# A bias product contracted over 128 rows in place of 3, in a fused graph-attention and expert-layer kernel

## The chip, the cores and the metric

The kernel runs on one core of one Trainium2 chip. The metric is the device time of one execution in microseconds. The engines are TensorE (PE in the profile, with its weight loads as PEld), VectorE (DVE), ScalarE (ACT), GpSimd (POOL) and SyncE (SP), which issues most DMAs.

## The reference, cut to what matters

```python
x = x + gnn(layernorm(x), adj, Wq, Wk)          # x: 4096 x 128, adj: 4096 x 4096 int32
x = x + ffn(layernorm(x), Wg, bg, bias, W1, b1, W2, b2)

# gnn: att = softmax(where(adj > 0, cos(Wk f, Wq f), -9e15)); 0.5 * att @ f + 0.5 * f
# ffn: 8 experts, top 2 of them for each row
gate_logits = x_flat @ Wg + bg + bias
topk_vals, topk_idx = top_k(gate_logits, 2)
combine = (one_hot(topk_idx, 8) * softmax(topk_vals)[..., None]).sum(axis=1)
h = relu(einsum('td,edh->teh', x_flat, W1) + b1)     # hidden width 256
y = einsum('teh,ehd->ted', h, W2) + b2               # the second layer and its bias
out = einsum('ted,te->td', y, combine)
```

The change is about `+ b2` alone.

## The kernel before, in words

The 4096 rows are cut into 8 chunks of 512 rows, numbered c = 0 to 7. Each chunk takes 16 steps, numbered p; n = 16c + p counts the 128 steps of the main loop. In step n TensorE issues, in program order: the masked scores of step n + 2 (`scores`, lines 765 to 770), the first expert layer of one or two routed tiles (`hidden`, lines 863 to 865, into `ps_z`), the product of the exponentials with the features (`attend`, lines 828 to 833, into `ps_o`), the second expert layer of the tile or tiles of the step before (`project`, lines 875 to 883, into `ps_y`), and the transposes of the rows of a coming tile (`turn_rows`, line 844). ScalarE makes the exponentials (643, 645), the relu (665) and the copies of transposed rows (652). VectorE makes the low parts (`e_l`, line 1131; `h_l`, line 1140), the mask (1056) and copies `ps_y` out after up to four tiles (`evict`, line 1148). Numbers are carried as a high f16 part and a low bf16 part, so most products are three matmuls.

The expert layer runs behind the attention. When a group of chunks is done (chunks 0-1, 2-3, 4-5 and 6), each row is sent to its two experts: GpSimd scatters the rows to DRAM with indirect DMAs (line 558), SyncE loads them back as tiles of 128 rows that belong to one expert, and one tile (in the last chunk two) is worked on in a step. There are 84 such tiles: 23, 23, 23 and 15. Before a group's first tile the normalised rows of the next chunk go through GpSimd's power (line 526), VectorE (1207), TensorE's transposes (942), ScalarE (681) and VectorE (1215), and `hidden` waits for that where both fall in neighbouring steps, since they share the bank `ps_z`. GpSimd does the scatter and that power in one program order.

The last chunk, 7, is not routed. After step 128 all 8 experts are computed for it in 16 half steps (`dense_hidden`, lines 897 to 899; `dense_project`, lines 911 to 919), mixed with the last routed tiles.

The bias b2 is added by TensorE as the first matmul of each accumulation. b2 is split in three bf16 parts, laid as rows 0 to 2 of `b2_p`, and multiplied with `ones3`, which holds ones: the sum over three rows is b2. `project` does this once for a tile (line 875, 128 columns, 84 times); `dense_project` once for an expert (line 911, 512 columns, 8 times). All other matmuls around them contract over 128 rows.

`b2_p` is filled by three small DMAs that ScalarE issues at step 15. `ones3` is set by GpSimd at the start, with the other constants (lines 475 to 482); TensorE's first instruction waits for these (`k_ok`).

Of the kernel before, what the change touches and what calls it, by code (L numbers as in the profile page):

```python
# [7 lines left out]
BF16 = mybir.dt.bfloat16  # L8
I32 = mybir.dt.int32
ALU = mybir.AluOpType  # L10
# [3 lines left out]
P = 128  # L14
SUB = 4
# [9 lines left out]
LEAST = 1.2e-38  # L25


def gnn_moe_layer(nc, x, adj, Wq, Wk, Wg, bg, bias, W1, b1, W2, b2, out):
    N, D = x.shape
    E_N, _, F = W1.shape  # L30
    T = N // P
    CH = SUB * P
# [72 lines left out]
    def tiles(n):  # L105

        return at_step.get(n, [])
# [3 lines left out]
    def turned_at(n):  # L111

        return [m for m in range(M_T) if STEP_OF[m] - (1 if STEP_OF[m] <= C * S else 2) == n]
# [23 lines left out]
    with ExitStack() as ctx:  # L137
        def sb(name, shape, dt):
            return ctx.enter_context(nc.sbuf_tensor(name, shape, dt))
# [4 lines left out]
        def sem(name):  # L144
            return ctx.enter_context(nc.semaphore(name))


        base = sb("base", [P, T, D], F32)
# [24 lines left out]
        b1c = sb("b1c", [P, B], F32)  # L173
        b2_in = sb("b2_in", [E_N, 3, D], F32)
        b2_s = sb("b2_s", [E_N, 3, D], BF16)
        b2_p = sb("b2_p", [3, E_N, D], BF16)
        ones3 = sb("ones3", [3, P], BF16)
        ident = sb("ident", [P, P], F32)
        ident_h = sb("ident_h", [P, P], F16)
        ident_b = sb("ident_b", [P, P], BF16)  # L180
# [2 lines left out]
        least = sb("least", [P, E_N, E_N], F32)  # L183
# [90 lines left out]
        k_set = sem("k_set")  # L274
        k_ok = sem("k_ok")
# [97 lines left out]
        def z_of(m):  # L373

            n = STEP_OF[m]
            i = tiles(n).index(m)
            bank = z_tail[n % 2] if n >= C * S else ps_z
            return bank[:, i * FB * P:(i + 1) * FB * P]
# [92 lines left out]
        @block.gpsimd  # L471
        def _(pool):
            for m, v in ((ident, 0.0), (ident_h, 0.0), (ident_b, 0.0), (mask_i, 0.0), (half, -0.5),
                         (least, LEAST), (ones3, 1.0)):
                nc.gpsimd.memset(m[:], v).then_inc(k_set, 1)
            nc.gpsimd.memset(xa[:, :, D:D + 1], 2.0).then_inc(k_set, 1)
            pool.wait_ge(k_set, 8)
            for m, v in ((ident, 1.0), (ident_h, 1.0), (ident_b, 1.0), (mask_i, MASK)):
                nc.gpsimd.affine_select(out=m[:], in_=m[:], compare_op=ALU.not_equal, fill=v, base=0,
                                        pattern=[[-1, P]], channel_multiplier=1).then_inc(k_ok, 1)  # L480

            nc.gpsimd.affine_select(out=least[:], in_=least[:], compare_op=ALU.is_ge, fill=0.0, base=0,
                                    pattern=[[-1, E_N], [1, E_N]], channel_multiplier=0).then_inc(k_ok, 1)

# [26 lines left out]
            for m, v in ((before, 1.0), (every, 1.0), (below, 1.0), (xs[:, 0, 0, :], 0.0)):  # L511
# [3 lines left out]
                                    pattern=[[1, P]], channel_multiplier=-1).then_inc(k2_ok, 1)  # L515
            nc.gpsimd.affine_select(out=below[:], in_=below[:], compare_op=ALU.is_gt, fill=0.0, base=0,
                                    pattern=[[1, E_N], [-1, E_N]], channel_multiplier=0).then_inc(k2_ok, 1)
# [78 lines left out]
        def _(act):  # L596
# [37 lines left out]
            def exps(n, u):  # L634

                if n >= 2:
                    act.wait_ge(el_ok, n - 1)
                if n >= ER:
                    act.wait_ge(pv, n - ER + 1)
                for b in range(PAIR):  # L640
                    v = PAIR * n + b
                    act.wait_ge(s_ps, v + 1)
                    A.activation(e_f[:, n % 2, b * CH:(b + 1) * CH], ps_s[:, v % 3, :], ACT.Exp, scale=SC).then_inc(e_ok, 1)  # L643
                act.wait_ge(e_ok, PAIR * (n + 1))
                A.activation(e_h[:, u], e_f[:, n % 2], ACT.Copy).then_inc(eh_ok, 1)  # L645
# [23 lines left out]
            def weights_high(i):  # L669

                dst, src, r = piece(i, (w1h, w2h))
                if i == 0:
                    act.wait_ge(gate_in, 4 * 16)
                    A.activation(wgh[:], wg[:], ACT.Copy, scale=W_SCALE)
                    act.wait_ge(wff_in, 64)
                A.activation(dst[:, r], src[:, r], ACT.Copy, scale=W_SCALE).then_inc(wff_h, 1)

            def transposed(c):

                act.wait_ge(t_ps, c + 1)  # L680
                A.activation(x2h[:, bass.ds(c * CH, CH)], ps_z[:], ACT.Copy).then_inc(t_h, 1)

            def gate(c):

                act.wait_ge(g_d, c + 1)
                A.activation(gate_e[:], lg[:], ACT.Exp).then_inc(g_e, 1)
# [5 lines left out]
            for n in range(C * S):  # L692
                c, p = divmod(n, S)
                if n < C * S - 2:
                    exps(n + 2, (n + 2) % ER)
                if c == 0 and 2 <= p < 2 + PIECES:
                    weights_high(p - 2)
                if c == 0 and p == S - 1:

                    act.wait_ge(b2_ok, 3)  # L700
                    for i in range(3):
                        act.dma_start(b2_p[i:i + 1], b2_s[:, i:i + 1, :]).then_inc(b2_moved, 16)
                if c > 0 and p == TURN_X:
                    transposed(c - 1)
                if c > 0 and p == GEXP:
                    gate(c - 1)
                for m in tiles(n):
                    if m in FIRST_TILE:
                        act.wait_ge(idx_ok, FIRST_TILE.index(m) + 1)
                    hidden(m, z_of(m))  # L710
                for m in turned_at(n):
                    turned_rows(m)
# [30 lines left out]
        @block.tensor  # L743
        def _(pe):
            M = nc.tensor
            pe.wait_ge(k_ok, 5)
            pe.wait_ge(w_in, 4 * 16)
            for k in range(2):
                M.transpose(ps_y[:, k, :], wkq_in[:, k, :], ident[:])
# [151 lines left out]
            def dense_project(p):  # L901

                e, f = divmod(p, FB)
                v = e % 2
                y = y_of[v]
                if f == 0:
                    if e == 1:
                        pe.wait_ge(g_rd, C)
                    if e >= 2:
                        pe.wait_ge(d_free, e - 1)  # L910
                    M.matmul(y, ones3[:], b2_p[:, e:e + 1, :].broadcast_to([3, SUB, D]),
                             start=True, stop=False, skip_group_check=True)
                pe.wait_ge(d_hl, p + 1)
                d = slice((f * E_N + e) * D, (f * E_N + e + 1) * D)
                for s in range(SUB):
                    w = slice(f * CH + s * P, f * CH + (s + 1) * P)
                    M.matmul(y[:, s, :], e_h[:, v, w], w2h[:, d], start=False, stop=False, skip_group_check=True)
                    M.matmul(y[:, s, :], e_h[:, v, w], w2l[:, d], start=False, stop=False, skip_group_check=True)
                    mm = M.matmul(y[:, s, :], e_l[:, v, w], w2h[:, d], start=False, stop=(f == FB - 1),
                                  skip_group_check=True)  # L920
                mm.then_inc(d_y, 1)
# [538 lines left out]
```

## Time and profile before

| | |
|---|---|
| median of 3 runs | 620.06 us (620.04 to 620.44) |
| the profiled execution's own time | 623.18 us |
| its span in the profile | 621.4 us |
| TensorE matmuls, busy | 558.0 us, 90% of the span |
| VectorE, busy | 490.5 us, 79% |
| ScalarE, busy | 428.9 us, 69% |
| GpSimd, busy | 203.3 us, 33% |
| mean granted TensorE clock | 0.977 of full speed |

A busy share is the time in which an engine works on something. Matmuls are pipelined: one of 128 columns is shown with a duration of about 0.22 us, though the next starts far sooner. What a matmul costs is therefore read from the distance between starts, not from its duration. The profiled execution took 623.18 us, 1.8 us more than its span and 3.1 us more than the median of the timed runs.

### The profile page before, as it was taken

The page shows a single profiled execution, that of the slowest core. Times are in us where ns is not written, and L with a number is a line of the kernel's source. Part 1 is how long each engine was busy: PE and PEld are TensorE (multiplying, and loading weights), DVE is VectorE, ACT ScalarE, POOL GpSimd, SP SyncE. Part 2 cuts the span into 40 slices and gives each one's busy share as a digit, 9 for nine tenths or more (in the row PEclk, how much of TensorE's full clock was granted, in tenths as well). Part 3 has the DMA queues.
Part 4 walks back from the last instruction along what each step waited for, and adds up shares of the span by engine and source line. Part 5 has one row for each costly group of instructions (what it writes and reads, how often), then busy time and mean ns, then how long its engine had stood idle before and what let it go on. Part 6 is the DMA issues. An engine that isn't in the chain of part 4 may idle for free.

```text
span 621.4 us, 17997 instructions
## 1 busy us (share of the span) xinstructions
PE 558.0 (90%) x6728; PEld 432.2 (70%) x6827; DVE 490.5 (79%) x1137; ACT 428.9 (69%) x744; POOL 203.3 (33%) x185
## 2 busy tenths in 40 slices
PE   2565799999999998999999999999999989978984
PEld 1454577777777776777777767787777767756652
DVE  6989577797588797667877887879778978866777
ACT  2577688777777776777777776777777666646763
POOL 4787100020020176000301764403007755601731
PEclk9879799999999999999999999999999999998998
DMA  9800667885345555455534565543435632223352
GB/s 284 267 1 2 197 187 219 255 257 195 137 159 194 179 192 178 155 170 171 171 138 169 200 205 183 167 167 128 175 124 184 215 134 66 74 64 88 88 140 68
DMA packets 67237, 98.59 MB, mean 159 GB/s; under 512 B 4153, under 2 KB 48977, under 8 KB 67153
## 3 DMA queue, kind: packets, MB, share of 16 engines
q1 hardware_dynamic: 62752, 89.92, 44.5%
q0 software_dynamic: 3584, 7.35, 3.9%
q8 instruction: 57, 0.93, 0.6%
q10 hardware_dynamic: 816, 0.16, 0.1%
q14 instruction: 28, 0.22, 0.1%
HBM read 80.63 MB, written 16.78 MB: 157 GB/s over the span
## 4 chain that ended last, share of the span: by engine, by line
PE 64%; DVE 11%; issue 11%; POOL 5%; DVEq 4%; ACT 3%; DMA 2%; ACTq 0%
PE ps_s L770 9%; PE ps_o L828 8%; PE ps_o L833 8%; PE ps_s L765 7%; PE ps_o L831 7%; PE ps_s L768 7%; PE ps_s L769 5%; POOL xs_rows L558 4%; PE ps_y L881 2%; PE ps_y L875 2%; PE ps_z L863 1%; PE ps_y L882 1%; PE ps_t L844 1%; PE ps_y L883 1%; DVE e_l L1346 1%
## 5 line engine op out<-in xcount | busy, mean ns | idle before, releaser
L643 ACT ACTIVATE e_f<-ps_s 128x512 f32<-128x512 f32 x256 | 152.5, 597 | 102.1 <-PE ps_s L770 100.0
L1131 DVE TENSOR_TENSOR e_l<-e_f,e_h 128x1024 bf16<-128x1024 f32 x128 | 159.5, 1246 | 71.5 <-ACT e_h L645 66.0
L828 PE MATMUL ps_o<-xa,e_h 128*128 128x129 f16 x1024 | 180.7, 221 | 0.3
L833 PE MATMUL ps_o<-xa,e_l 128*128 128x129 f16 x1024 | 180.8, 220 | 0.0
L831 PE MATMUL ps_o<-xl,e_h 128*128 128x128 bf16 x1024 | 180.6, 219 | 0.0
L645 ACT ACTIVATE e_h<-e_f 128x1024 f16<-128x1024 f32 x128 | 135.3, 1057 | 4.1
L828 PEld LDWEIGHTS ps_o<-xa,e_h 128*128 128x128 f16 x1024 | 100.1, 98 | 8.0 <-issue 1.7
L831 PEld LDWEIGHTS ps_o<-xl,e_h 128*128 128x128 f16 x1024 | 100.5, 98 | 6.3
L765 PE MATMUL ps_s<-mask_i,noedge 128*128 128x128 bf16 x1024 | 100.0, 221 | 3.1 <-ACT kqh L619 2.4
L770 PE MATMUL ps_s<-kqh,kql 128*128 128x512 f16 x256 | 97.8, 382 | 5.1 <-issue 0.2
L558 POOL DMA_INDIRECT xs_rows<-w_in,idx x56 | 64.6, 1153 | 111.7 <-issue 111.7
L833 PEld LDWEIGHTS ps_o<-xa,e_l 128*128 128x128 bf16 x1024 | 100.0, 98 | 0.0
L768 PE MATMUL ps_s<-kqh 128*128 128x512 f16 x256 | 98.0, 383 | 0.0
L765 PEld LDWEIGHTS ps_s<-mask_i,noedge 128*128 128x128 bf16 x1024 | 73.9, 99 | 34.6 <-ACT kqh L619 2.6
L1056 DVE TENSOR_SCALAR noedge<-adj_in 128x1024 bf16<-128x1024 int32 x128 | 94.9, 742 | 1.3
L526 POOL TENSOR_TENSOR rstd<-veps,half 128x4 f32<-128x4 f32 x8 | 15.7, 1964 | 192.5 <-DVE veps L1199 192.4
L769 PE MATMUL ps_s<-kql,kqh 128*128 128x512 bf16 x163 | 62.5, 384 | 0.0
L652 ACT ACTIVATE w_in<-ps_t 128x256 f16<-128x256 f16 x84 | 30.4, 383 | 26.7 <-PE ps_t L844 26.2
L770 PEld LDWEIGHTS ps_s<-kqh,kql 128*128 128x128 bf16 x256 | 25.3, 99 | 30.8 <-issue 1.1
L575 POOL DMA_INDIRECT xt_yg<-ys_rows,idx x32 | 37.3, 1167 | 27.9 <-DVEq L1162 19.7
L1140 DVE TENSOR_TENSOR w_in<-w_in 128x256 bf16<-128x256 f32 x84 | 35.8, 426 | 6.3
L665 ACT ACTIVATE w_in<-ps_z,b1c 128x128 f32<-128x128 f32 x124 | 37.2, 358 | 4.1 <-PE ps_z L865 3.9
(206 smaller groups left out, 1021.9 us busy)
## 6 DMA issues: line engine op xcount, KB each, us to landing
adj_in<-in_adj_dram SPq DMA_DIRECT2D x32, 2048.0 KB
xs_rows<-xs SPq DMA_DIRECT2D x18, 256.0 KB, 8.8
xs<-xs_rows SPq DMA_DIRECT2D x18, 256.0 KB, 9.0
ys_rows<-w_in SPq DMA_DIRECT2D x18, 256.0 KB, 2.4
base<-in_x_dram SPq DMA_DIRECT2D x4, 512.0 KB, 6.7
w_in<-in_L_ffn_W_dram SPq DMA_DIRECT2D x4, 512.0 KB, 13.1
out_dram<-base SPq DMA_DIRECT2D x8, 256.0 KB
xs_rows<-w_in,idx POOLq DMA_INDIRECT x56
```

The costliest lines, as they stand in the source:

```text
L558: nc.gpsimd.indirect_dma_start(out=xs_d[g], out_offset=bass.IndirectOffsetOnAxis(ap=idx[:, k, t:t + 1], axis=0), in_=x2r[:, i // SUB, i % ...
L643: A.activation(e_f[:, n % 2, b * CH:(b + 1) * CH], ps_s[:, v % 3, :], ACT.Exp, scale=SC).then_inc(e_ok, 1)
L645: A.activation(e_h[:, u], e_f[:, n % 2], ACT.Copy).then_inc(eh_ok, 1)
L765: M.matmul(o[:, s * P:(s + 1) * P], noedge[:, bass.ds(n & (RING - 1), 1), s, b * P:(b + 1) * P].rearrange("p a j -> p (a j)"), mask_i[:], ...
L768: M.matmul(o, kqh[:, 1, j], kqh[:, 0, ch], start=False, stop=False, skip_group_check=True)
L769: M.matmul(o, kqh[:, 1, j], kql[:, 0, ch], start=False, stop=False, skip_group_check=True)
L770: M.matmul(o, kql[:, 1, j], kqh[:, 0, ch], start=False, stop=True, skip_group_check=True).then_inc(s_ps, 1)
L828: M.matmul(ps_o[:, s, 0:D + 1], e_h[:, u, w], tile(xa, j), start=(j == 0 and s % 2 == 0), stop=False, skip_group_check=True)
L831: M.matmul(ps_o[:, s, 0:D], e_h[:, u, w], tile(xl, j), start=False, stop=False, skip_group_check=True)
L833: mm = M.matmul(ps_o[:, s, 0:D + 1], e_l[:, u, w], tile(xa, j), start=False, stop=True, skip_group_check=True)
L1056: V.tensor_scalar(noedge[:, bass.ds(n & (RING - 1), 1)].rearrange("p a s j -> p (a s) j"), adj_in[:, b, :, q * SW:(q + 1) * SW], 0, None, ...
L1131: V.tensor_tensor(e_l[:, u], e_f[:, n % 2], e_h[:, u], ALU.subtract).then_inc(el_ok, 1)
```

## The change

`b2_p` and `ones3` get 128 rows. GpSimd sets `b2_p` to zero at the start, and clears `ones3` below row 2. The two bias matmuls then contract over 128 rows, of which 125 hold zeros. Three waits count one more.

```diff
-        b2_p = sb("b2_p", [3, E_N, D], BF16)
-        ones3 = sb("ones3", [3, P], BF16)
+        b2_p = sb("b2_p", [P, E_N, D], BF16)
+        ones3 = sb("ones3", [P, P], BF16)
...
             for m, v in ((ident, 0.0), (ident_h, 0.0), (ident_b, 0.0), (mask_i, 0.0), (half, -0.5),
-                         (least, LEAST), (ones3, 1.0)):
+                         (least, LEAST), (ones3, 1.0), (b2_p, 0.0)):
                 nc.gpsimd.memset(m[:], v).then_inc(k_set, 1)
...
-            pool.wait_ge(k_set, 8)
+            pool.wait_ge(k_set, 9)
...
+            nc.gpsimd.affine_select(out=ones3[:], in_=ones3[:], compare_op=ALU.is_ge, fill=0.0, base=2,
+                                    pattern=[[0, P]], channel_multiplier=-1).then_inc(k_ok, 1)
...
                     act.wait_ge(b2_ok, 3)
+                    act.wait_ge(k_set, 9)
                     for i in range(3):
                         act.dma_start(b2_p[i:i + 1], b2_s[:, i:i + 1, :]).then_inc(b2_moved, 16)
...
-            pe.wait_ge(k_ok, 5)
+            pe.wait_ge(k_ok, 6)
...
-                    M.matmul(y, ones3[:], b2_p[:, e:e + 1, :].broadcast_to([3, SUB, D]),
+                    M.matmul(y, ones3[:], b2_p[:, e:e + 1, :].broadcast_to([P, SUB, D]),
                              start=True, stop=False, skip_group_check=True)
```

In `project` the text of the matmul stays (line 875 before); its operands have 128 rows now. No instruction on TensorE, VectorE or ScalarE is added, taken away or moved; GpSimd has two more at the start.

## Rows read from the trace of the kernel before

**Rows 1.** The page: shares of the chain that ended last, by engine.

```profile
PE 64%; DVE 11%; issue 11%; POOL 5%; DVEq 4%; ACT 3%; DMA 2%; ACTq 0%
```

**Rows 2.** Timeline of PE around one bias product: start us, duration us, instruction.

```profile
256.51 0.22 PE L833 MATMUL ps_o<-xa,e_l 128*128 128x129 f16 x1
256.67 0.23 PE L875 MATMUL ps_y<-b_p,ones 3*128 x1
256.82 0.23 PE L881 MATMUL ps_y<-w2h,w_in 128*128 x1
256.89 0.22 PE L882 MATMUL ps_y<-w2l,w_in 128*128 x1
256.94 0.22 PE L883 MATMUL ps_y<-w2h,w_in 128*128 x1
```

**Rows 3.** Line 875 in three stretches: count, ns min/median/max, first and last start us.

```profile
L875 PE MATMUL ps_y<-b_p,ones x46: 211/225/225, 256.7 to 485.3; 3*128 x46
...
L875 PE MATMUL ps_y<-b_p,ones x14: 224/225/225, 505.1 to 546.1; 3*128 x14
...
L875 PE MATMUL ps_y<-b_p,ones x24: 211/224/284, 550.1 to 594.1; 3*128 x24
```

**Rows 4.** Timeline of PE: line 865, then the first attend matmul of three steps.

```profile
335.77 0.22 PE L865 MATMUL ps_z<-w_in,w1l 128*128 128x128 f16 x1
...
335.99 0.22 PE L828 MATMUL ps_o<-xa,e_h 128*128 128x129 f16 x1
...
339.54 0.22 PE L828 MATMUL ps_o<-xa,e_h 128*128 128x129 f16 x1
...
343.69 0.22 PE L828 MATMUL ps_o<-xa,e_h 128*128 128x129 f16 x1
```

**Rows 5.** Two stretches: length; PE, PEld, DVE, ACT, POOL busy; PEclk; DMA share; GB/s.

```profile
393.23:397.38 4.15, 4.10 (x56) 3.27 (x54) 3.58 (x7) 3.27 (x7) 2.72 (x3) 1.00 0.13 32
570.00:572.00 2.00, 2.00 (x20) 1.91 (x18) 0.37 (x2) 0.66 (x2) 0.90 (x1) 0.50 0.14 34
```

**Rows 6.** Timeline of PE around one bias product of 512 columns, in the tail.

```profile
577.05 0.22 PE L883 MATMUL ps_y<-w2h,w_in 128*128 x1
577.20 0.39 PE L911 MATMUL ps_o<-b_p,ones 3*128 3x512 bf16 x1
577.52 0.23 PE L917 MATMUL ps_o<-w2h,e_h 128*128 128x128 f16 x1
```

**Rows 7.** Timeline of POOL, DVE and PE where a scatter ends, twice.

```profile
360.29 1.86 POOL L526 TENSOR_TENSOR rstd<-veps,half 128x4 f32<-128x4 f32 x1
...
364.24 1.11 DVE L1207 TENSOR_SCALAR xc<-base,mv,rstd 128x128 f32<-128x128 f32 x4
...
466.44 1.55 POOL L558 DMA_INDIRECT xs_rows<-w_in,idx  x1 [32.78 <-issue]
...
489.52 2.09 POOL L526 TENSOR_TENSOR rstd<-veps,half 128x4 f32<-128x4 f32 x1
...
491.65 1.11 DVE L1207 TENSOR_SCALAR xc<-base,mv,rstd 128x128 f32<-128x128 f32 x4 [0.34 <-POOL rstd L526]
...
499.22 0.23 PE L863 MATMUL ps_z<-w_in,w1h 128*128 128x128 f16 x1 [1.52 <-issue]
```

**Rows 8.** The chain in order of time, tail: start us, length us, what.

```profile
556.11 0.21 PE ps_y L875
...
575.94 0.21 PE ps_y L875
...
592.46 0.32 PE ps_o L911
```

**Rows 9.** Timeline of POOL and PE at the start; in brackets the idle time before.

```profile
6.81 1.04 POOL L489 TENSOR_TENSOR rstd<-veps,half 128x4 f32<-128x4 f32 x1 [3.43 <-DVE veps L1052]
...
7.88 0.66 PE L749 MATMUL ps_y<-ident,wkq_in 128*128 128x128 f32 x2 [7.88 <-DMA b_in<-in_L_ffn_b_dram]
```

**Rows 10.** Line 502 on POOL: count, ns min/median/max, first and last start us.

```profile
L502 POOL TENSOR_TENSOR e_l<-e_f,e_h x5: 2125/2127/2135, 27.5 to 51.3; 128x1024 bf16<-128x1024 f32 x5
```

## The prediction, made before the changed kernel had run

> **What bounds the kernel now.** I read the chain that ended last first, then the distances between matmul starts, then the places where TensorE waits. The chain is on PE for 64% of the span [rows 1]. In the main loop the steps follow each other at the pace of TensorE's instruction stream: in a heavy step of 4.15 us PE is busy 4.10, DVE 3.58, ACT 3.27 and the clock is granted in full [rows 5]. So there a matmul that costs less shortens the step, until the step is down to 3.58. The reader is to see this by three step starts [rows 4]. The step from 335.99 to 339.54 (3.55 us) has one tile's first layer and row transposes but no second layer; the next, from 339.54 to 343.69 (4.15 us), has the second layer as well, seven matmuls, line 875 and six more. So a second layer costs 0.60 us of the step.
>
> **What the bias product costs now.** A matmul of 128 columns costs the distance to the next start, 0.055 us (256.89 to 256.94) [rows 2]. Seven of them should take 0.39 us, and they take 0.60. The missing 0.21 us lies on both sides of the three-row product. From the last attend matmul (256.51) to line 875 (256.67) it is 0.16, from there to line 881 (256.82) 0.15, and from there to line 882 0.07 [rows 2]: together 0.38 for three distances that at 0.056 take 0.17. Extra cost: 0.21 us per product. The same shape stands at the 512-column product of the tail: 0.15 ahead of it (577.05 to 577.20) and 0.32 behind it (577.20 to 577.52), where 512 columns at four times 0.0535 take 0.214 [rows 6]: 0.10 and 0.11 too much, so about 0.2 again. That product has no address from a register, unlike line 875, so the address isn't the cause; line 863 opens accumulations too, and from the line 865 ahead of it (335.77) over 863, 864 and 865 to line 828 (335.99) it is 0.22 us, four plain distances [rows 4], so opening isn't the cause either. What is left that the two bias lines share is that they alone contract over 3 rows between neighbours of 128: TensorE seems to finish what is in flight when the number of rows changes, on the way in and on the way out.
>
> By that reading the rows say that the change takes 0.21 us from each product. Bounds for one product after the change: the plain 0.056 us from below (nothing in the trace passes 128 columns faster), and from above what it takes now, 0.27 us (0.056 + 0.21), if the rows aren't the cause. I take the plain one, since the operands become like those of line 881 in every respect.
>
> Here the Trainium skill speaks against the change: "TensorE: Matmul & The Clock Gate", in the table of "Why this matters for your kernels", says that a single matmul contracted over 32 rows takes the same time as one over 128; by that rule the edit gives nothing. The duration column agrees with it (0.23 beside 0.22 us [rows 2]) and the distances don't. The same page, on the DRAIN phase, has one matmul's drain overlap the next one's fill; the distances of 0.15 to 0.16 read like an overlap that is lost.
>
> **The sum, by stretches.** The 84 products of line 875 lie 46 in 256.7 to 485.3, 14 in 505.1 to 546.1, and 24 in 550.1 to 594.1 [rows 3]; line 911 adds 8 in the tail.
>
> First stretch, 46 products. Not all of it comes through. The scatter of the third group and GpSimd's power after it run at GpSimd's own pace from 466.44 to 491.61 (489.52 + 2.09), and at their end VectorE already waits, 0.34 us [rows 7]; from there the chain goes over VectorE to line 863 at 499.22, where TensorE has waited 1.52 us [rows 7]. Five products start in that window, so 5 x 0.21 = 1.05 us turn into a longer wait. At the second group's scatter the power ends at 362.15 (360.29 + 1.86) and VectorE takes its result at 364.24, 2.1 us later [rows 7]; six products start beside that scatter, 1.26 us, less than the 2.1, so they count. (Were the room not there, another 1.26 would go.) Sum: 41 x 0.21 = 8.6 us.
>
> Second stretch, 14 products, two in a step: 14 x 0.21 = 2.9 us. In the last steps TensorE waits for ScalarE's copies, but that is a latency behind its own transposes, which come earlier by what is saved ahead of them, so nothing is lost.
>
> Tail. Here waits for ScalarE and VectorE alternate with TensorE work, and the chain tells which products count. I count 11 of line 875 in it, from 556.11 to 591.86, and 3 of line 911, the last at 592.46 [rows 8]. Six of the 11 come right behind a wait, like that at 575.94, and lose only the gap behind them, 0.1 each: 0.6. Five follow a matmul, the next line 875 behind that at 575.94 among them: 5 x 0.21 = 1.05. The three of line 911: 0.6. Sum 2.3 us. From below it could be 0 (each saved bit swallowed by a wait for ACT), from above all 32 products, 6.7. I take 2.3, since the chain has named these. After 593 the tail's pace is VectorE's, and nothing changes.
>
> Start of the kernel: GpSimd gains a memset of 1024 elements per partition and one more select, and `ones3` becomes taller. The nearest row of that size is an arithmetic instruction of 1024 elements at 2.13 us [rows 10]; a memset can cost nothing at the least, and that much at the most. GpSimd sits idle for 3.43 us before its next instruction, which waits for VectorE, and TensorE's first matmul waits for a DMA until 7.88 [rows 9]. Even 2.13 + 0.3 for the select fits in 3.43, so the cost is 0; were the cover gone, it would be at most these 2.4 us. ScalarE's added wait at step 15 is for a memset of the first microseconds: 0. The three DMAs into `b2_p` keep their sizes.
>
> Total: 8.6 + 2.9 + 2.3 = 13.8 us. The profiled execution would go from 623.18 to 609.4; on the median of the runs, 620.06 - 13.8 = 606.3 us.
>
> **Rivals.**
>
> *No effect: the gap isn't that of the rows.* If it comes with the bias product as such (its operands, that no other line uses), all stays: 620 us. For it speak the page's rule and that the trace before has no 128-row version of this product. Against it speaks that two lines with different outputs, widths and addresses pay the same 0.2 us [rows 2, 6]. 8%.
>
> *Half.* Only one of the two gaps goes (one belongs to the rows, one to the bias product), or the saved time turns into waits at more places than the third scatter. Half of 13.8 gives 613.2 us. Against it: VectorE and ScalarE have 0.5 us and more to spare in a heavy step [rows 5]. 6%.
>
> *Slower: the granted clock in the tail.* In 570 to 572 us the clock stands at 0.50, which is 1.2 GHz, after TensorE had been idle in several pieces, though TensorE is busy for all of these 2 us [rows 5]. Less work per step makes TensorE idler in the tail. If the low level came to hold for the whole of 550 to 594, the TensorE pieces of its chain, about 3.4 us in each cycle of 7.7 (575.94 to the next wait of ScalarE), would double: 44 / 7.7 x 3.4 = 19 us more, against 13.8 saved, so 625 us. It wins from 31 us at the low level on. Against it: the stretch after 572 is at full clock with the same sort of gaps, and the saving is a few per cent of its work. 3%.
>
> **How the numbers follow.** The forecast (a saving of 9 to 17.6 us) has 81%, no effect 8%, half 6%, slower 3%; 2% is left for a waiting place that I haven't seen. The range: from below, the tail's upper bound, 6.7 in place of 2.3, gives 601.9, of which all would have to count, and I stop at 602.5; from above, a tail of nothing and the second scatter without room, 2.3 + 1.26 less, give 609.9, and another microsecond for VectorE in the way where a chunk ends gives 611.0. Half, no effect and slower lie outside with 17 in 100. Faster than before by over 0.2% (1.2 us, about what a measurement of this kernel can tell from no change): 88%; within: 8%; slower: 4%.
>
> **What would show it.** After the change the distances around line 875 are 0.055 to 0.06 us on both sides; a step with a second layer is 3.94 us long in place of 4.15, and one like that at 335.99 keeps 3.55; around line 911 it is 0.06 and 0.21. The wait ahead of line 863 at the third group's first tile grows by about 1 us (or sits at line 942). The time from the first tile to the end of the main loop shrinks by 11.5 us. The forecast is wrong if the distances stay, if one side alone shrinks, or if the steps shrink and the tail gives it back at a lower clock.

## The result, and the profile after

The changed kernel took 614.18 us (median of 4, 610.55 to 614.97) beside 620.05 us (4 runs, 619.68 to 620.44): ratio 0.987, 95% interval 0.984 to 0.990. A second comparison, on another chip, gave 612.86 us (6 runs) beside 620.89 us (15 runs): ratio 0.986 (0.983 to 0.990). So the change saves 6 to 8 us, where 13.8 were forecast; 606.3 us was forecast, with a range of 602.5 to 611.0. The direction was right, the size was not.

On spread, since the terms below are small: TensorE's clock stands at half speed for short stretches whose place differs between executions of one kernel, and 50 single runs of before lie between 619.5 and 625.7 us, the longer ones mostly with the lower mean clock (correlation -0.75 over the 26 runs of one comparison). An example is the time around the loading of the first tile. Windows of before, then of after (columns as in [rows 5]; the work in them is not quite the same):

```profile
246.00:254.00 8.00, 5.88 (x54) 4.24 (x56) 5.63 (x16) 3.42 (x7) 0.93 (x1) 0.79 0.61 194
```

```profile
246.00:254.00 8.00, 6.20 (x86) 4.96 (x83) 6.09 (x17) 4.87 (x9) 1.76 (x2) 1.00 0.41 119
```

The clock is 0.79 against 1.00, and the step in there (54, with nothing of the change in it) takes 7.48 against 5.52 us; about 0.4 of that is a longer wait for a DMA (2.20 against 1.80 us), the rest goes with the clock. So the two profiled executions (623.18 and 613.49 us) must not be subtracted whole. What follows compares stretches: from the first step with a tile (56) to step 127, and the tail. A "step" is the distance between the first attend matmul (line 828, now 831) of one step and that of the next.

After the change lines 526 to 911 of the old numbering lie 2 or 3 further on: 875 is 878, 881 is 884, 911 is 914, 863 is 866, 1140 is 1143, 1148 is 1151. The page of after, busy times (in the chain that ended last PE has 64%, as in [rows 1]):

```profile
PE 553.6 (90%) x6827; PEld 434.3 (71%) x6827; DVE 491.0 (80%) x1137; ACT 428.0 (70%) x744; POOL 204.7 (33%) x187
```

The shares hardly move, which shows how little they tell of a change of 1%. The distances tell more. Timeline of PE in after, around the first bias product, the answer to [rows 2]:

```profile
256.27 0.22 PE L836 MATMUL ps_o<-xa,e_l 128*128 128x129 f16 x1
256.33 0.22 PE L878 MATMUL ps_y<-b_p,ones 128*128 x1
256.39 0.22 PE L884 MATMUL ps_y<-w2h,w_in 128*128 x1
256.44 0.22 PE L885 MATMUL ps_y<-w2l,w_in 128*128 x1
```

0.06, 0.06 and 0.05 us stand where 0.16, 0.15 and 0.07 stood. Both gaps are gone. The durations (0.22) are what they were; only the distances moved.

The weight loads of the same product show where the time sat. Timeline of PEld, before and then after:

```profile
256.66 0.09 PEld L875 LDWEIGHTS ps_y<-b_p,ones 3*128 3x128 bf16 x1
```

```profile
256.28 0.10 PEld L878 LDWEIGHTS ps_y<-b_p,ones 128*128 128x128 bf16 x1
```

After the change the load starts with the matmul ahead of it (256.27). Before, it started 0.15 us behind that matmul (256.51) and right with its own (256.67), so the load was held back as well.

Three steps of after, in windows. The first is an ordinary one (63); in the next (64) VectorE finishes the chunk that has just ended, and the third is the one behind it:

```profile
282.56:286.50 3.94, 3.94 (x57) 3.23 (x55) 2.40 (x9) 3.15 (x7) 0.00 (x0) 1.00 0.63 201
286.50:291.11 4.61, 4.27 (x57) 3.37 (x55) 4.32 (x11) 3.15 (x7) 0.00 (x0) 1.00 1.01 369
291.11:295.16 4.05, 4.05 (x57) 3.29 (x55) 3.82 (x14) 3.15 (x7) 0.80 (x1) 1.00 0.12 36
```

The ordinary step is 3.94 us long, exactly as forecast. The step of 4.61 has the same TensorE work; VectorE (third pair, 4.32 us busy) holds it up.

### Where the time went, step by step

Read from the starts of the attend matmuls in both traces:

```
                        before    after    saved   forecast
step 56 to step 116     238.99   232.59     6.40      8.6
step 116 to step 127     49.86    48.49     1.37      2.9
step 127 to the end      77.34    75.65     1.69      2.3
  the same, before without
  the slow clock of 568-572
  (three other kernels)  76.4-76.5 75.65    0.8
```

```
step        56-63  64    65    68    74    80    81    82    91    100   112   113   121   123   126
before      4.15  4.40  4.15  4.14  3.69  4.40  3.70  3.87  4.15  4.15  3.70  3.70  4.51  3.99  4.61
after       3.94  4.61  4.05  4.21  3.49  4.61  3.69  3.90  4.30  4.33  3.60  3.94  4.09  4.96  4.23
```

Two of the 14 products of the second row's forecast start in step 127, behind the cut. The second of them starts 2.06 us after that step before and 2.01 us after it in after, so they add 0.05 us to the 1.37.

Ordinary steps shrink by 0.21 us for each product (0.42 with two). A dozen steps (those of the table from 64 to 123 save 74 and 121, with 96) shrink by less than that, by nothing, or grow, and they are the same ones in a second profile of after (64 at 4.60, 80 at 4.66, 123 at 4.93). The main loop's gap to the forecast lies in these. All 46 products of the first stretch would make 9.7 us, and 3.3 are missing: 0.8 in steps 64 and 80, 0.8 in the steps behind them (65, 81, 82, and 96 in the same place of the next chunk), 1.0 in steps 68, 91 and 100, and 0.6 in steps 112 and 113 beside the third scatter.

**At the end of a chunk (64, 80).** VectorE's `finish` of the chunk falls in these steps. The DVE timeline of before around the chunk's end:

```profile
285.81 0.16 DVE L1170 TENSOR_SCALAR den<-ps_o 128x4 f32<-128x4 f32 x1 [1.60 <-PE ps_o L833]
...
288.90 0.42 DVE L1140 TENSOR_TENSOR w_in<-w_in 128x256 bf16<-128x256 f32 x1
289.24 0.68 DVE L1148 COPY w_in<-ps_y 128x512 f32<-128x512 f32 x1
```

The bias product of before starts at 290.05, 0.13 us after this copy's end (289.24 + 0.68): it already waited for it. The same place in after, DVE and then PE:

```profile
284.12 0.16 DVE L1173 TENSOR_SCALAR den<-ps_o 128x4 f32<-128x4 f32 x1 [1.39 <-PE ps_o L836]
...
287.55 0.68 DVE L1151 COPY w_in<-ps_y 128x512 f32<-128x512 f32 x1
```

```profile
288.36 0.21 PE L878 MATMUL ps_y<-b_p,ones 128*128 x1 [0.34 <-DVE w_in L1151]
```

From `finish` (line 1170, now 1173), which runs once attend of the chunk is done, over `e_l`, the two halves of h and `evict` to the bias product it is 285.81 to 290.05 before and 284.12 to 288.36 after: 4.24 us both times. Whatever TensorE saves in between only makes it wait, here for two products, 0.42 us (steps 63 and 64 together: 8.55 us before and 8.55 after).

**The steps behind it (65, 81, 82, 96, 112, 113).** There the product waits for `h_l`, which VectorE makes late since `evict` and the four residual additions (line 1187, now 1190) stand ahead of it:

```profile
288.98 1.14 DVE L1190 SCALAR_TENSOR_TENSOR base<-xn,self_w,base 128x128 f32<-128x128 f32 x4
...
291.77 0.42 DVE L1143 TENSOR_TENSOR w_in<-w_in 128x256 bf16<-128x256 f32 x1
```

`h_l` ends at 292.19 and the product of after starts at 292.47, 0.28 later, where in an ordinary step it is 1.8 us (282.13 to 283.92). In before `h_l` was 0.37 us ahead at this place (294.26) and 0.13 at another (361.64). So the spare time there was smaller than two savings of 0.21. The trace writes no idle time at this product; 0.12 to 0.13 us is the least by which any product follows its operand (at 429.33 and 358.27 in after), so that much of the spare is latency.

**Steps 68, 91 and 100.** These aren't at a chunk's end. DVE and then PE of step 91 in after:

```profile
392.58 0.68 DVE L1151 COPY w_in<-ps_y 128x512 f32<-128x512 f32 x1
```

```profile
393.40 0.22 PE L878 MATMUL ps_y<-b_p,ones 128*128 x1
```

The product follows the end of `evict` (393.26) by the least distance, 0.13 us, and so it does in step 68 (`evict`) and in step 100 (`h_l`). In before it followed them by 0.92, 0.52 and 0.55 us, more than one saving of 0.21. But in the steps just ahead VectorE has the normalisation (68, 100) or a `mix` (91), and it has little idle time: its work did not come earlier by as much as TensorE's, so the savings of several steps together used the spare time up.

**Step 123.** VectorE's routing (line 1278) of the last group must come before TensorE's line 866. Timelines of DVE and PE in after:

```profile
516.09 1.30 DVE L1162 SCALAR_TENSOR_TENSOR base<-xt_yg,gw,base 128x128 f32<-128x128 f32 x4
...
519.51 0.17 DVE L1278 TENSOR_TENSOR diff<-ps_z,by 128x32 f32<-128x32 f32 x1
```

```profile
522.44 0.23 PE L866 MATMUL ps_z<-w_in,w1h 128*128 128x128 f16 x1 [0.42 <-issue]
```

In before the same routing started at 526.46 and TensorE had no wait at 530.12. Counted from the start of step 117, step 123 starts 1.66 us sooner in after (24.93 us in place of 26.59), but VectorE's `mix` (line 1162) only 0.34 sooner (22.49 in place of 22.83), and the routing 0.34 as well. VectorE has no idle time over 0.32 us from 506.26 to 519.51: it is full there, and it is the bound. Step 127 is like it: there `evict` ends at 537.34 and the first product starts at 537.48, while in before it had 1.03 us to spare.

**The scatters** [rows 7]. At the second one the room was there, as forecast: VectorE takes the power's result 1.2 us after its end in place of 2.1, and step 84 is 5.03 us long in both. The third starts at 460.27 and its power ends at 484.97; VectorE waits 0.34 us for it, as before:

```profile
485.00 1.11 DVE L1210 TENSOR_SCALAR xc<-base,mv,rstd 128x128 f32<-128x128 f32 x4 [0.34 <-POOL rstd L528]
```

```profile
492.57 0.23 PE L866 MATMUL ps_z<-w_in,w1h 128*128 128x128 f16 x1 [1.53 <-issue]
```

From the first scatter instruction to line 866 it is 32.30 us in place of 32.78. The 0.48 us between them are GpSimd's own: from that instruction to the end of the power it takes 24.70 us in place of 25.17, and the tenth of the 16 scatter instructions takes 1.33 in place of 1.75 us. That instruction takes 1.33 to 1.35 us in `after_again`, `late_zero` and `rows96` as well, and 1.74 or 1.75 in `start_only`, `rows32` and `rows64`; why is not shown. So this stretch is bound by GpSimd, as forecast, and that 0.6 and not 1.05 us were lost in it was luck. TensorE's wait at the first tile is 1.53 and not 1 us longer; the part that was lost shows in steps 112 and 113 in its place (together 7.40 before, 7.54 after).

**The tail.** PE in after, one cycle:

```profile
574.43 0.22 PE L878 MATMUL ps_y<-b_p,ones 128*128 x1 [0.76 <-DVE w_in L1151]
574.55 0.22 PE L884 MATMUL ps_y<-w2h,w_in 128*128 x1
...
575.00 0.22 PE L878 MATMUL ps_y<-b_p,ones 128*128 x1
575.20 0.22 PE L884 MATMUL ps_y<-w2h,w_in 128*128 x1
...
575.65 0.38 PE L914 MATMUL ps_o<-b_p,ones 128*128 128x512 bf16 x1
575.86 0.22 PE L920 MATMUL ps_o<-w2h,e_h 128*128 128x128 f16 x1
...
576.53 0.28 PE L847 MATMUL ps_t<-ident_h,xs 128*128 128x128 f16 x2
```

Around line 914 it is 0.06 and 0.21 us, as forecast [rows 6]. But behind the wait the two line 878 keep distances of 0.12 and 0.20 us to line 884, though all have 128 rows: TensorE has just been let go, and seems to take its instructions no faster than they come (argued from these rows; no run was made for it). Behind the wait in before line 881 followed line 875 by 0.14 us (583.79), so there the change gave 0.02 and not 0.1 us. The same cycle in before:

```profile
583.65 0.21 PE L875 MATMUL ps_y<-b_p,ones 3*128 x1 [0.34 <-DVE w_in L1148]
...
585.99 0.28 PE L844 MATMUL ps_t<-ident_h,xs 128*128 128x128 f16 x2
```

2.34 us before and 2.10 after: 0.24 saved, where two products of line 875 and one of line 911 would make 0.5. The wait ahead of it grew from 0.34 to 0.76 us, so what the rest of the cycle saved went into a wait for `evict`.

### The profile page after: what moved, and what is told of

Same layout as the page of the kernel before. It is cut to its first block, busy times and chain, and to the rows that moved or that the text cites. A ratio compares the mean times of both kernels' runs of the same rounds, so it can differ in the third digit from the quotient of the medians.

```text
span 611.7 us, 18099 instructions
## 1 busy us (share of the span) xinstructions
PE 553.6 (90%) x6827; PEld 434.3 (71%) x6827; DVE 491.0 (80%) x1137; ACT 428.0 (70%) x744; POOL 204.7 (33%) x187
## 4 chain that ended last, share of the span: by engine, by line
PE 64%; issue 10%; DVE 10%; POOL 6%; DVEq 4%; ACT 3%; DMA 2%; ACTq 1%
PE ps_o L831 8%; PE ps_o L836 8%; PE ps_s L768 7%; PE ps_o L834 7%; PE ps_s L772 7%; PE ps_s L771 7%; PE ps_s L773 7%; POOL xs_rows L560 4%; PE ps_y L885 1%; PE ps_z L866 1%; PE ps_y L884 1%; PE ps_t L847 1%; DVE e_l L1349 1%; PE ps_y L886 1%; PE ps_z L868 1%
## 5 line engine op out<-in xcount | busy, mean ns | idle before, releaser
L772 PE MATMUL ps_s<-kql,kqh 128*128 128x512 bf16 x256 | 97.7, 382 | 0.0
```

The costliest lines, as they stand in the source:

```text
L772: M.matmul(o, kqh[:, 1, j], kql[:, 0, ch], start=False, stop=False, skip_group_check=True)
```

## The experiments

**First: what is it in the change that saves?** `start_only` has all that the change adds at the start and in the waits, while both products read three rows only.

```diff
-                M.matmul(o, ones3[:], b2_p[:].rearrange("p a d -> p (a d)")[:, bass.ds(e, P)],
+                M.matmul(o, ones3[0:3], b2_p[0:3].rearrange("p a d -> p (a d)")[:, bass.ds(e, P)],
...
-                    M.matmul(y, ones3[:], b2_p[:, e:e + 1, :].broadcast_to([P, SUB, D]),
+                    M.matmul(y, ones3[0:3], b2_p[0:3, e:e + 1, :].broadcast_to([3, SUB, D]),
```

> The changed kernel with its additions at the start (GpSimd's memset and select, the counts of the waits) and its tall tiles, but both bias products read rows 0 to 2 alone, as before. Theory A (only the number of rows in the product pays): about 620 us, and runs as close together as those of the kernel before (0.8 us apart). Theory B (the additions at the start shift the preamble and cost what the changed kernel falls short by, some 2 to 5 us): 622 to 625 us, or runs 4 us apart.

Measured: 620.84 us (12 runs), ratio to before 1.001 (0.999 to 1.003); ordinary steps 4.15. The runs lie 4.7 us apart and those of before beside them 5.6, so the additions don't spread them either. The additions cost nothing, and the whole gain hangs on the rows of the two products.

`late_zero` keeps 128 rows and moves the clearing of the two buffers from the start to GpSimd's second batch of constants, at 64 us. (The select on `ones3` and the counts of the waits move with it and are left out here.)

```diff
-                         (least, LEAST), (ones3, 1.0), (b2_p, 0.0)):
+                         (least, LEAST)):
...
-            for m, v in ((before, 1.0), (every, 1.0), (below, 1.0), (xs[:, 0, 0, :], 0.0)):
+            for m, v in ((before, 1.0), (every, 1.0), (below, 1.0), (xs[:, 0, 0, :], 0.0), (ones3, 1.0), (b2_p, 0.0)):
```

> The changed kernel with the memset of b2_p and the two instructions on ones3 moved behind GpSimd's work of the first 62 us, so the start is instruction for instruction that of the kernel before. Theory A: the same as the changed kernel, 611 to 615 us, since its shortfall comes from places where TensorE waits for VectorE. Theory B (the start costs it): 609 to 611 us.

Measured: 611.99 us (6 runs), ratio 0.986 (0.984 to 0.988); step 56 to 127 280.91 us beside 281.08 in after. The difference to after (612.86 in the second comparison) is within the spread, so the place of the clearing is worth nothing that shows. The traces agree: step 0 starts at 73.14 us in before, and at 74.86, 73.61 and 72.21 in after, `after_again` and `rows96`, which share the additions at the start.

**Second: which number of rows?** `rows32`, `rows64` and `rows96` are the changed kernel with that many rows in both buffers:

```diff
-        b2_p = sb("b2_p", [P, E_N, D], BF16)
-        ones3 = sb("ones3", [P, P], BF16)
+        b2_p = sb("b2_p", [32, E_N, D], BF16)
+        ones3 = sb("ones3", [32, P], BF16)
```

(64 and 96 likewise; the operand of line 914 gets the same number.)

> Both bias products contract over 32 rows (zeros below three). If a change between any two numbers of rows costs, or between one 32-row strip and the whole array: distances around the bias product as with 3 rows, 0.15 to 0.16 us on both sides, steps of 4.15 us, 620 us. If 3 rows were slow because they are fewer than 32: plain distances of 0.055 us, steps of 3.94, 612 to 614 us.

> Both bias products contract over 64 rows. Theory S (any change between a part of the 128 rows and all of them costs, in strips of 32): gaps of 0.15 to 0.16 us on both sides as with 3 and 32, steps of 4.15. Rival (only the single strip is slow, or the gap shrinks with the rows): less than 0.12 us a side.

> Both bias products contract over 96 rows. Theory S: gaps of 0.15 to 0.16 us as with 64. Rival: 96 rows are treated as the whole array, since they are more than two of the four strips: plain distances of 0.055 us and steps of 3.94.

PE timelines of the three kernels around the first bias product, 32, 64 and 96 rows:

```profile
259.76 0.22 PE L836 MATMUL ps_o<-xa,e_l 128*128 128x129 f16 x1
259.91 0.23 PE L878 MATMUL ps_y<-b_p,ones 32*128 x1
260.07 0.23 PE L884 MATMUL ps_y<-w2h,w_in 128*128 x1
```

```profile
256.93 0.22 PE L836 MATMUL ps_o<-xa,e_l 128*128 128x129 f16 x1
257.09 0.23 PE L878 MATMUL ps_y<-b_p,ones 64*128 x1
257.25 0.23 PE L884 MATMUL ps_y<-w2h,w_in 128*128 x1
```

```profile
257.52 0.22 PE L836 MATMUL ps_o<-xa,e_l 128*128 128x129 f16 x1
257.58 0.22 PE L878 MATMUL ps_y<-b_p,ones 96*128 x1
257.64 0.22 PE L884 MATMUL ps_y<-w2h,w_in 128*128 x1
```

32 rows: 621.14 us (10 runs), ratio 0.999 (0.998 to 1.001), steps 4.15. 64 rows: 623.06 us (one run), steps 4.15. 96 rows: 610.87 us (one run), steps 3.94. The 96 rows went against the theory of strips and with its rival. So 3, 32 and 64 rows pay the two gaps in full, 96 and 128 pay nothing. It isn't the height as such, which would give a slope, but a switch with a step somewhere between 64 and 96. For 64 and 96 rows this rests on the distances, which are the same in every ordinary step; the two times are single runs.

**Third: is the price that of the product or that of the switch?** `twice3` is the kernel before, with line 875 issued twice in a row (the second overwrites the first).

```diff
-                M.matmul(o, ones3[:], b2_p[:].rearrange("p a d -> p (a d)")[:, bass.ds(e, P)],
-                         start=True, stop=False, skip_group_check=True)
+                for _ in range(2):
+                    M.matmul(o, ones3[:], b2_p[:].rearrange("p a d -> p (a d)")[:, bass.ds(e, P)],
+                             start=True, stop=False, skip_group_check=True)
```

> The kernel before with line 875's product of 3 rows issued twice in a row (the second starts the sum anew, so the sum is the same). If the cost lies in the switch between row counts, the second costs a plain 0.056 us: 84 x 0.056 = 4.7 us of TensorE time, some 4 us on the median, 624 us, and steps of 4.21 us. If each product of 3 rows is slow by itself (0.27 us), it is 84 x 0.27 = 23 us, steps of 4.42 us, some 638 us.

```profile
258.96 0.22 PE L833 MATMUL ps_o<-xa,e_l 128*128 128x129 f16 x1
259.11 0.28 PE L876 MATMUL ps_y<-b_p,ones 3*128 x2
259.32 0.23 PE L882 MATMUL ps_y<-w2h,w_in 128*128 x1
```

The two products are one row here. 0.15 us ahead of them as before, and 0.21 to the next in place of 0.15: the second one costs 0.06 us. Ordinary steps are 4.20 in place of 4.15 and the whole 623.99 us (7 runs, ratio 1.005, 1.003 to 1.008). A product with few rows is as cheap as any other; what costs 0.1 us is each passage between it and its neighbours of 128 rows.

The Trainium skill, "TensorEngine Tiling (Array Packing)", states under "Key Properties" that changing the tiling mode, and not just the tile, drains TensorE, and lists under "Available Configurations" modes of 128, 64 and 32 rows. The rows above agree: 3 and 32 rows, and 64, each pay between neighbours of 128, 96 don't, and two alike in a row pay once. In these traces the price is 0.10 us more on each side. That it is a drain is the Trainium skill's word for it: the rows show the matmul and its weight load both held back, and not which of them is waited for.

**Fourth: where did the rest go?** `after_again` is the changed kernel once more, as the base of the next runs.

> The changed kernel itself, once more, beside the kernel before on the same chip, since its four runs lay 4.4 us apart and those of the kernel before in the last call 5.6 us apart. Theory A (the spread is that of both kernels, from stretches of low clock at the start and the end): median 611 to 613 us, ratio to before 0.984 to 0.988, like the kernel with the late zeroing. Theory B (the additions at the start cost 2 us): 613.5 to 615 us.

Measured: 612.86 us, ratio 0.986 (0.983 to 0.990); step 56 to 127 280.94 us.

`evict_early` runs the `evict` that falls on a chunk's end ahead of `e_l`, right behind `finish`.

```diff
-                for j in evicted_at(n - 2):
-                    evict(j)
+                if p != 0:
+                    for j in evicted_at(n - 2):
+                        evict(j)
...
+                    if n + 1 < C * S:
+                        for j in evicted_at(n - 1):
+                            evict(j)
```

> The changed kernel, in which VectorE, at the last step of a chunk, copies a finished piece of ps_y right after the chunk's attention result and not behind the next e_l and the next hidden parts. Theory V (TensorE's saving is lost where it waits for VectorE's queue: for this copy ahead of the bias product in steps 64 and 80): steps 64 and 80 shrink from 4.61 to 4.2 to 4.3 us, some 0.3 us each, the rest stays; total 0.6 us or so, too little for the median. If that wait isn't the cause (line 885 and the like are merely slow there): no step changes.

Measured: 614.28 us (4 runs), ratio 0.989 (0.984 to 0.993), no gain over after; the expectation for steps 64 and 80 was missed. Step 65 fell to 3.94 and 81 to 3.51, but 64 grew to 4.77, 68 to 4.34 and 80 to 4.72. PE of this kernel at the chunk's end:

```profile
287.94 0.22 PE L878 MATMUL ps_y<-b_p,ones 128*128 x1 [0.44 <-DVE w_in L1143]
```

The product now waits for `h_l` (line 1143) where it waited for `evict`, since `e_l` and h moved behind it. The same VectorE work stands ahead of the product in either order, so the order is not what costs, but the length of the chain from `finish` on.

`no_resid` takes the four residual additions out; its output lacks the half of the normalised input that they add.

```diff
-                for s in range(SUB):
-                    t = c * SUB + s
-                    V.scalar_tensor_tensor(tile(base, t), tile(xn, t), self_w[:, s:s + 1], tile(base, t),
-                                           ALU.mult, ALU.add)
-                dve.drain()
```

> The changed kernel without the four instructions by which VectorE adds the residual of a chunk (1.14 us a chunk, line 1190), so the outputs lack 0.5 times the normalised input. Theory V (in the steps after a chunk's end VectorE's whole load, 4.32 us busy of 4.61 in step 64, sets the pace, whatever its order): steps 64 and 80 shrink from 4.61 to at most 4.2, steps 65, 81, 82 and 113 to 3.95 or 3.5 or so; about 0.8 us less for each of the four chunk ends with expert tiles. If the order alone were at fault, as the two reorderings were made to test, the steps stay.

Measured, one run: 610.67 us. Steps 65, 81, 82 and 113 fall from 4.05, 3.69, 3.90 and 3.94 to 3.94, 3.49, 3.50 and 3.50, and 96 from 4.14 to 4.01, so there the late `h_l` was the cause; step 64 stays at 4.60 and 80 is 4.67, so at the chunk's end itself it was not the additions but the chain of 4.24 us shown above (no run made that chain shorter). Half the expectation came true. Step 91 grew, from 4.30 to 4.51. From step 56 to 116 it takes 231.60 us beside 232.59: these additions account for about 1 us.

`resid_later` does the residual additions and the statistics behind them one step later each; the normalisation behind these keeps its step.

```diff
-    RESID, STATS, NORM, TURN_X, LOW_X, GATE, RANK, GEXP, WEIGH, COUNT, ROUTE = 0, 1, 3, 4, 5, 6, 7, 8, 9, 10, 11
+    RESID, STATS, NORM, TURN_X, LOW_X, GATE, RANK, GEXP, WEIGH, COUNT, ROUTE = 1, 2, 3, 4, 5, 6, 7, 8, 9, 10, 11
```

> The changed kernel with the residual of a chunk on VectorE in the second step of the next chunk in place of the first, so that finish and residual don't stand in neighbouring steps. Theory V: the wait ahead of the bias product moves: steps 64, 80, 96, 112 shrink by 0.2 to 0.4 us each, and step 65 and 81 grow by less; total -1 to 0 us. If VectorE's queue isn't what holds TensorE there, nothing changes.

Measured: 616.60 us (8 runs), ratio 0.992 (0.989 to 0.995), slower than after. Steps 65, 81, 82 and 113 fall to 3.95, 3.49, 3.50 and 3.49 as they did without the additions. That is the other way round than expected: step 64 (4.66) didn't shrink, and 65 and 81 did. But steps 68 and 100 grow by 0.2 us each (4.40 and 4.56), and so does the step of a group's first tile: 84 from 5.02 to 5.40, 116 from 6.04 to 6.79 and 117 from 3.41 to 4.69. PE of this kernel:

```profile
493.58 0.23 PE L866 MATMUL ps_z<-w_in,w1h 128*128 128x128 f16 x1 [2.08 <-issue]
```

2.08 us of waiting in place of 1.53, while from the first scatter (461.20) to this matmul it is 32.38 us, beside 32.30 in after. So the third scatter keeps its pace, and what steps 113 and the like gave turned into a longer wait at the group's first tile. At the second scatter (84) GpSimd's power now waits for VectorE's statistics:

```profile
359.80 2.18 POOL L528 TENSOR_TENSOR rstd<-veps,half 128x4 f32<-128x4 f32 x1 [0.73 <-DVE veps L1202]
```

Step 117 is longer where TensorE's clock is low for most of it, in this profile, behind the longer wait (granted clock 0.57):

```profile
494.00:498.00 4.00, 3.97 (x39) 3.68 (x37) 2.45 (x6) 1.14 (x4) 3.39 (x3) 0.57 0.47 144
```

In after the same step is at full clock (493.60 to 497.01). From step 56 to 127 this profile takes 1.5 us more than that of after; the medians lie 3.7 us apart (616.60 and 612.86), and the rest of that was not followed. The late `h_l` is again shown as a cause, and this is not a cure.

`mix_later` moves two of the last chunk's `mix` from steps 10 and 12 to 12 and 13, away from the routing.

```diff
-                if c in (5, 7) and p in (8, 10, 12, 14):
-                    mix((c - 5) // 2 * 4 + (p - 8) // 2)
+                at = (8, 10, 12, 14) if c == 5 else (8, 12, 13, 14)
+                if c in (5, 7) and p in at:
+                    mix((c - 5) // 2 * 4 + at.index(p))
```

> The changed kernel with two of VectorE's mixes in chunk 7 moved from steps 10 and 12 to 12 and 13, so that the one at step 10 no longer stands ahead of the routing of the last group. Theory V: step 123, which grew from 3.99 to 4.96 us with the change, since TensorE there waits for VectorE's routing, is back at 4.0 to 4.2: 0.8 us. If it is the loading of the tiles' owners from memory that is exposed whatever VectorE does, it stays at 4.96.

Measured: 613.39 us (4 runs), ratio 0.986 (0.982 to 0.991), as after. Step 123 fell from 4.96 to 4.00, so `mix` ahead of the routing is what held TensorE up. Step 126 grew from 4.23 to 4.89 in return, and step 127 to the end takes 76.85 us in place of 75.65. PE of this kernel in step 127, 2.36 us after its start (1.42 in after):

```profile
536.65 0.22 PE L878 MATMUL ps_y<-b_p,ones 128*128 x1 [0.83 <-DVE w_in L1151]
```

It waits for `evict`. VectorE has one `mix` more in step 125 and runs behind from there: the `mix` of step 126 starts 3.02 us after the step's start, in after 1.43. So the moved work holds TensorE up at its new place.

`mix_sooner` moves the first two the other way, from steps 8 and 10 to 6 and 8, on top of `late_zero` (the lines shown are against `mix_later`). The window of step 118 in after has VectorE busy for 2.91 of 4.77 us, so there is room:

```diff
-                at = (8, 10, 12, 14) if c == 5 else (8, 12, 13, 14)
+                at = (8, 10, 12, 14) if c == 5 else (6, 8, 12, 14)
```

> The kernel with late zeroing, and VectorE's mixes of chunk 7 at steps 6, 8, 12 and 14 in place of 8, 10, 12 and 14, so that the one at step 10 is out of the way of the last routing, and the gathers on GpSimd that follow a mix come sooner, not later. Expected: step 123 at 4.0 us in place of 4.95, and no wait in its place at step 126, where the mixes moved backwards gave back 0.66 us: 0.9 us less than the kernel with late zeroing, 611 us, ratio to before 0.984. If the routing has to wait for another thing, 612 us.

Windows of steps 118 and 123, of after and then of `mix_sooner`:

```profile
497.01:501.78 4.77, 4.77 (x74) 4.06 (x71) 2.91 (x10) 3.27 (x6) 3.24 (x3) 1.00 0.29 86
...
518.53:523.49 4.96, 4.54 (x55) 3.27 (x54) 4.36 (x12) 4.22 (x8) 3.05 (x4) 1.00 0.38 107
```

```profile
494.67:499.45 4.78, 4.78 (x75) 4.07 (x72) 3.85 (x14) 3.28 (x6) 3.87 (x4) 1.00 0.32 89
...
516.37:520.37 4.00, 4.00 (x55) 3.29 (x54) 3.20 (x10) 3.29 (x7) 0.00 (x0) 1.00 0.25 70
```

Measured: 610.63 us (5 runs, 610.28 to 611.73), ratio 0.982 (0.979 to 0.985). VectorE's work moved into step 118 (3.85 in place of 2.91 us) at no cost in length, step 123 is 4.00 long, and step 126 keeps 4.20. Only 121 grows, from 4.09 to 4.27. This is the best version of the study. That it beats `late_zero` (611.99) and after (612.86) is shown by the stretch from step 56 to 127 alone, 280.17 us beside 280.91 and 281.08 (two profiles of after, this one and 280.94, differ by 0.14); the ratios overlap.

## Why the prediction was right and wrong

**What the bias product costs: right.** Forecast 0.21 us too much for each product, 0.1 on either side, for rows and not for the address or the opening. Distances of 0.06 us, steps of 3.94, and 3.55 kept where there is no second layer, are as forecast; steps of 3.49 (with no first layer, 3.70 before) and 4.77 (two tiles, 5.19 before) follow by the same 0.21. `start_only`, `rows32` and `twice3` leave no other cause than the number of rows. "When the number of rows changes" was too wide, as 96 rows between neighbours of 128 cost nothing. The rival of no effect (620 us) falls. The table in "Why this matters for your kernels" of "TensorE: Matmul & The Clock Gate", in the Trainium skill, gives one matmul over 32 rows the time of one over 128. The durations agree with it (0.23 and 0.22 us), and so do two small products in a row (0.06 us). Between neighbours of 128 rows the distances differ (0.15 and 0.16 against 0.06 us), and they decide.

**The start: right.** The memset of `b2_p` took 0.97 us, inside the forecast of 0 to 2.13:

```profile
1.63 0.97 POOL L475 MEMSET b_p<- 128x1024 bf16 x1
...
7.06 1.04 POOL L491 TENSOR_TENSOR rstd<-veps,half 128x4 f32<-128x4 f32 x1 [2.51 <-DVE veps L1055]
```

GpSimd's idle time fell from 3.43 to 2.51 us [rows 9], so the cover held.

**The sum of the first stretch, 41 x 0.21 = 8.6 us: wrong, 6.4 came.** All 46 products would be 9.7 us; 1.05 were written off for the third scatter and 3.3 were lost. The step that failed is the one that let every product outside a scatter count because VectorE and ScalarE have 0.5 us and more to spare in a heavy step [rows 5]. That is a busy share of one ordinary step. What decides is how long ahead of the bias product `h_l` and `evict` end, and at a chunk's end that was 0.13 us (`evict`, 290.05), 0.37 (`h_l`, 294.26), 0.29 and 0.13 us (357.85 and 361.64) in the trace of before. It could have been read there. In steps 68, 91 and 100 it was 0.52, 0.92 and 0.55 us, more than one saving, and it was used up by the savings of the steps ahead, since VectorE could not come earlier by as much as TensorE. The range's microsecond for VectorE at a chunk's end named the right place, but 1.6 us were lost there, and 1.0 in steps 68, 91 and 100, which it didn't name.

**The second stretch, 2.9 us: wrong, 1.4 came.** "So nothing is lost" failed at step 123: the text looked at ScalarE's copies in the last steps, and it was VectorE's routing behind its `mix`, 0.97 us in one step, and `evict` in step 127, another 0.4. With `mix` elsewhere (`mix_later`) that step is 4.00.

**The third scatter: half right.** That GpSimd's pace bounds this stretch held. The loss was forecast as 1.05 us and a longer wait at line 863; the wait stayed (1.52, then 1.53), and 0.6 us were lost in steps 112 and 113, the smaller sum only because GpSimd itself took 0.47 us less.

**The tail, 2.3 us: mis-sized, 0.8 came.** The term counted each product in the chain at its full-clock price of 0.21, or 0.1 behind a wait. Measured is 0.24 us in a cycle with three products. Behind a wait line 884 follows line 878 at 0.12 to 0.20 us, with 128 rows too; the distance there wasn't all the switch's (0.14 before the change). And the wait for `evict` grew, from 0.34 to 0.76 us.

**The sum again.** 6.4 + 1.4 + 0.8 = 8.6 us, beside 8.0 us between the medians of the second comparison (620.89 to 612.86) and 5.9 in the first. The half rival (613.2 us, "the saved time turns into waits at more places than the third scatter", 6%) is what happened, in time (612.86 and 614.18) and in mechanism; its chance was far too low. The other condition of that rival, one gap for the rows and one for the bias product, is ruled out by 0.06 us on both sides. The slower clock in the tail did not come: the tail is 75.6 to 75.7 us long in the profiles of after, `after_again`, `late_zero` and `mix_sooner`, and 76.4 to 76.5 in `start_only`, `rows32` and `rows64`.

## What to carry to other kernels

Read a matmul's cost from the distance between starts, and look at its neighbours: a small product between full-height ones is best padded with zero rows to full height, if its operands can have them. A saving on the bounding engine is worth its size times the number of places at which the next engine's result is early enough, and early enough means by all that has been saved since that engine last had idle time, and not by one saving; so walk through the ends of chunks and groups and measure there how long ahead each operand is ready, since one ordinary step's busy shares say nothing of these. When the saving has moved the bound, look for work of the new bound that can go into a step with room: here one pair of numbers gave 0.7 us more of the main loop.

## What the runs showed of the hardware that was not expected

96 rows behave like 128 (0.06 us on both sides) and 64 like 3 (0.16 and 0.16). The weight load of the small product is held back with it: it starts 0.15 us behind the matmul ahead, where otherwise it starts with it. A second three-row product in a row costs 0.06 us. After a wait, some of the distances between equal 128-row products are 0.11 to 0.20 us for about the next 1 us (574.43 to 575.54), where in a stream they are 0.055. And stretches of half clock (0.50, which is 1.2 GHz) stand at other places in each execution (568 to 572 us in one of before, 541 to 544 in one of after, 548 to 551 in `start_only`), and single runs of one kernel differ by up to 6 us; terms of under 2 us can only be told from stretches.
